# Projections token by token instead of channel by channel, with gates loaded by DMA

### Which function is being tuned?

```python
# first block; m holds shift, scale and gate, one row of C per sequence
m = silu(mod) @ w_ada + b_ada
h = _self_attn(_ln(x) * (1 + sc_msa) + sh_msa, w_qkv, b_qkv, w_so, b_so)     # ends in o @ w_so + b_so
x = x + h * g_msa
h = _topk_cross_attn(_ln(x) * (1 + sc_mca) + sh_mca, context, ...)           # ends in o @ w_co + b_co
x = x + h * g_mca
u = (_ln(x) * (1 + sc_mlp) + sh_mlp) @ w_m1 + b_m1
x = x + (silu(u[..., :HID]) * u[..., HID:] @ w_m2 + b_m2) * g_mlp
# second block
combined = concatenate([nx, evidence, anchor], -1)
router_probs = softmax(combined @ router_W + router_b)                       # 3 experts
routed = sum(expert_out * router_probs[..., None], -2)
out = x + sigmoid(silu(combined @ gate_w1 + gate_b1) @ gate_w2 + gate_b2) * (routed @ out_w + out_b)
```

### What does the change do?

The two attention output projections and the second MLP layer take the activations as the stationary operand and the weights as the moving one, so that their products come out with tokens on the partitions. Their biases come in through one more matmul each, from a table of bf16 parts (`bias_parts`, `row_of`) that the last layer used already. The gates are computed with sequences on the partitions in setup, written to DRAM, and loaded for each group and gate with a broadcast over the partitions, into one of two slots (512 KB a load). VectorE multiplies the product with the gate and adds the residual. The three transposes back are gone. The router's four products are written to four partition ranges of 32 and summed after the transpose. The order of some steps and the table `BESIDE` are new; the first half of the MLP's hidden values is halved in ScalarE's copy instead of in the gate.

```diff
@@ -73,10 +74,10 @@
 STAGE_A = (
     [("q", 1), ("k", 1), ("first_scores", 0)]
     + attention_steps(0)
-    + [("k", 2), ("project", 1), ("v", 2), ("residual", 1), ("ln", 2), ("turn_x", 2), ("q", 2),
+    + [("k", 2), ("project", 1), ("residual", 1), ("ln", 2), ("v", 2), ("turn_x", 2), ("q", 2),
        ("first_scores", UNITS)]
     + with_next(attention_steps(1), (12, 19, 22, 26, 29))
-    + [("v_next", 0), ("project", 2), ("v_next", 1), ("residual", 2)]
+    + [("v_next", 0), ("project", 2), ("residual", 2), ("v_next", 1)]
 )
...
@@ -90,9 +91,9 @@
 
 
 
-BESIDE = [1, 1, 1, 0, 1, 0, 2, 1, 0, 2, 1, 0, 0, 1, 1, 1, 2, 0, 3, 1, 0, 1, 2, 0, 2, 2, 0, 1, 0, 1, 1, 0, 0,
-          2, 2, 0, 2, 5, 0, 2, 3, 2, 0, 3, 3, 1, 2, 1, 1, 4, 2, 4, 0, 1, 3, 0, 0, 1, 0, 2, 0, 1, 2, 0, 1, 0,
-          0, 0, 0, 1, 0, 0]
+BESIDE = [1, 1, 0, 1, 0, 0, 2, 1, 0, 2, 1, 0, 2, 1, 0, 1, 2, 0, 3, 1, 0, 2, 1, 0, 0, 1, 3, 1, 0, 1, 0, 0, 1, 2,
+          1, 2, 2, 2, 3, 1, 2, 2, 1, 2, 3, 2, 2, 1, 2, 3, 3, 2, 1, 1, 1, 1, 0, 1, 0, 1, 2, 1, 0, 1, 3, 0, 0, 0,
+          0, 0, 0, 0]
 
...
@@ -356,6 +357,11 @@
             b, n = B_USE[name, i]
             return b, FIRST_67 + (r - 1) * B_COUNT[b] + n
 
+        def gate_use(i, r):
+
+            u = 3 * r + i
+            return u % 2, 16 * (u // 2 + 1)
...
+            sp.dma_start(gates_d[:, :, :], gate_rows[:, :, :]).then_inc(R["gates_kept"], 16)
+            sp.wait_ge(R["gates_kept"], 16)
+
+            def load_gate(i, r):
+                u = 3 * r + i
+                sp.dma_start(gate_of[:, u % 2, :, :], gates_d[G * r:G * r + G, i, :].unsqueeze(0).to_broadcast([P, G, C]))\
+                    .then_inc(R[f"gate_loaded{u % 2}"], 16)
+
+            load_gate(0, 0)
+            load_gate(1, 0)
+
             def after(use):
...
@@ -445,8 +465,13 @@
                 now[0] = r
                 with_a, with_b = r < NG, r > 0
                 if with_a:
+                    if with_b:
+                        after(use_b("down", 1))
+                        load_gate(1, r)
+                    after(use_a("y1", 1))
+                    load_gate(2, r)
                     if r + 1 < NG:
-                        after(use_a("r1", 1))
+                        sp.wait_ge(R["x1_ready"], 4 * r + 2)
...
@@ -464,6 +489,9 @@
                     for b in range(G):
                         sp.wait_ge(R["summed"], G * (r - 1) + b + 1)
                         sp.dma_start(out_d[r - 1, b], mix[:, b, :]).then_inc(s_out, 16)
+                if r + 1 < NG:
+                    after(use_a("y2", 1))
+                    load_gate(0, r + 1)
 
...
+                    for j in range(4 * k, 4 * k + 4):
                         for kk in range(KC):
-                            last = mm(ps[:, m % 4 * B:(m % 4 + 1) * B], w_ada[:, kk, m * P:(m + 1) * P],
+                            last = mm(ps[:, j % 4 * B:(j % 4 + 1) * B], w_ada[:, kk, ADA[j] * P:(ADA[j] + 1) * P],
                                       siluT[:, kk, :], start=kk == 0, stop=kk == KC - 1)
+                elif name == "gates":
+                    for i in range(2 * k, min(2 * k + 2, N_GATES)):
+                        for kk in range(KC):
+                            last = mm(ps[0:B, i % 2 * C:(i % 2 + 1) * C], siluT[:, kk, :],
...
@@ -724,14 +759,16 @@
                                   w[:, kk, c0:c0 + C], start=kk == 0, stop=kk == KC - 1)
                 last.then_inc(f, 1)
 
-            def turn_back(names, source, fill):
+            def to_tokens(names, k, fill, row, weight, source):
 
                 for p in range(2):
                     ps, f = fill((names, p))
+                    pe.wait_ge(R["o_ready"], 2 * G * now[0] + (k - 1) * G + 2 * p + 2)
                     for b in range(2):
-                        for c in range(KC):
-                            last = nc.tensor.transpose(ps[:, b * C + c * P:b * C + (c + 1) * P],
-                                                       source[:, c, (2 * p + b) * P:(2 * p + b + 1) * P], ident[:, :])
+                        o, at = ps[:, b * C:(b + 1) * C], (2 * p + b) * P
+                        mm(o, row_of[:, row, :], bias_parts[:, :], start=True, stop=False)
+                        for kk in range(KC):
+                            last = mm(o, source[:, kk, at:at + P], weight[:, kk, :], start=False, stop=kk == KC - 1)
                     last.then_inc(f, 1)
 
...
-                    has(use_a(f"y{k}", 0))
-                    has(use_a(f"y{k}", 1))
-                    turn_back(f"r{k}", yT[k], fill_a)
+                    to_tokens(f"y{k}", k, fill_a, *((R_SO, w_so) if k == 1 else (R_CO, w_co)), oT)
 
...
@@ -804,21 +836,20 @@
                         last = mm(ps[:, :], w_m1[:, kk, c0:c0 + P], hB[:, kk, :], start=kk == 0, stop=kk == KC - 1)
                     last.then_inc(f, 1)
                 elif name == "mlp_down":
-                    m, quarter = k // 4, k % 4
+                    p, quarter = k // 4, k % 4
                     if quarter == 0:
-                        fill_b(("down", m))
-                    b = use_b("down", m)[0]
-                    for kk in (2 * quarter, 2 * quarter + 1):
-                        if m == 0:
+                        fill_b(("down", p))
+                    bk = use_b("down", p)[0]
+                    b, half = quarter // 2, quarter % 2
+                    o, at = bank[bk][:, b * C:(b + 1) * C], (2 * p + b) * P
+                    if half == 0:
+                        mm(o, row_of[:, R_M2, :], bias_parts[:, :], start=True, stop=False)
+                    for kk in range(4 * half, 4 * half + 4):
+                        if k < 2:
                             has(use_b("b", kk))
-                        last = mm(bank[b][:, :], w_m2[:, kk, m * P:(m + 1) * P], hidden[:, kk, :],
-                                  start=kk == 0, stop=kk == MC - 1)
+                        last = mm(o, hidden[:, kk, at:at + P], w_m2[:, kk, :], start=False, stop=kk == MC - 1)
                     if quarter == 3:
-                        last.then_inc(filled[b], 1)
-                elif name == "residual_b":
-                    has(use_b("down", 0))
-                    has(use_b("down", 1))
-                    turn_back("r3", hB, fill_b)
+                        last.then_inc(filled[bk], 1)
                 elif name == "query":
                     ps, f = fill_b(("query", k))
                     if k == 0:
...
@@ -857,15 +888,13 @@
                         if kk >= KC:
                             has(use_b("evidence", kk - KC))
                         source = hB if kk < KC else evT
-                        last = mm(ps[0:E, :], w_r[:, kk, :], source[:, kk % KC, :], start=kk == 0,
-                                  stop=kk == 2 * KC - 1)
+                        last = mm(ps[32 * kk:32 * kk + 32, :], w_r[:, kk, :], source[:, kk % KC, :], start=True, stop=True)
                     last.then_inc(f, 1)
                 elif name == "router_turn":
                     ps, f = fill_b(("router", 1))
                     has(use_b("router", 0))
                     for b in range(G):
-                        last = nc.tensor.transpose(ps[:, b * E:(b + 1) * E], logitT[:, b * P:(b + 1) * P],
-                                                   ident[0:E, 0:E])
+                        last = nc.tensor.transpose(ps[:, b * P:(b + 1) * P], logitT[:, b * P:(b + 1) * P], ident[:, :])
                     last.then_inc(f, 1)
                 elif name in ("expert_x", "expert_v"):
                     w, c0 = (w_e1, k * P) if k < EC else (w_g1, (k - EC) * P)
...
@@ -1051,8 +1083,6 @@
                     copy_turned(k)
                 elif name == "last_b":
                     copy_inverse(k // 2)
-                elif name == "project":
-                    modulated(yT[k][:, 0, :], use_a(f"y{k}", 0), (GA1, GA2)[k - 1], (GB1, GB2)[k - 1], now[0])
 
             def step_b(name, k):
...
@@ -1066,11 +1096,8 @@
                     if k >= 2:
                         use = use_b("b", k - 2)
                         act.wait_ge(drained[use[0]], use[1] + 1)
-                    f_(z[:, k % 2, :], ps[:, :], ACT.Identity, bias=b_m1[:, k:k + 1])
+                    f_(z[:, k % 2, :], ps[:, :], ACT.Identity, scale=0.5, bias=b_m1h[:, k:k + 1])
                     f_(th[:, k % 2, :], ps[:, :], ACT.Tanh, scale=0.5, bias=b_m1h[:, k:k + 1]).then_inc(d, 1)
-                elif name == "mlp_down" and k % 4 == 3:
-                    m = k // 4
-                    modulated(hB[:, m, :], use_b("down", m), GA3 + m, GB3 + m, now[0] - 1)
                 elif name == "query":
                     copied(qs[:, k, :], use_b("query", k))
...
@@ -1087,12 +1114,11 @@
                 elif name == "router":
                     ps, d = take(use_b("router", 0))
                     for b in range(G):
-                        last = f_(logitT[:, b * P:(b + 1) * P], ps[0:E, b * P:(b + 1) * P], ACT.Identity,
```

(160 more changed lines are left out.)

13 lines of the change are left out of this document (2 added, 11 removed).

### What does the profiler show before the change?

The page is one execution under the profiler, slowest core; times in us unless marked ns, Lnnn a source line. Parts: engine busy times, 40 slices in busy tenths (PEclk is TensorE's granted clock), DMA queues, the critical chain, the costliest instruction groups (busy, mean ns, idle before and its releaser), DMA issues.

```text
span 3721.8 us, 54714 instructions
## 1 busy us (share of the span) xinstructions
PE 3450.4 (93%) x17304; PEld 2011.3 (54%) x17304; DVE 2398.8 (64%) x11486; ACT 1967.6 (53%) x5952; POOL 167.1 (4%) x270
## 2 busy tenths in 40 slices
PE   6779999999999999999999999999999999999978
PEld 5445655556555465655546565555656555565535
DVE  1574948668494765848577584866749486684832
ACT  3445565554555555465555556555455655545523
POOL 0000000000000000000000000000000000000000
PEclk6889999999999999999999999999999999999989
DMA  6000000000000000000000000000000000000000
GB/s 189 23 1 24 5 2 24 7 24 7 13 14 4 23 7 23 7 7 21 4 23 7 23 7 6 20 5 23 7 24 5 2 24 7 24 7 5 11 3 6
DMA packets 51387, 61.90 MB, mean 17 GB/s; under 512 B 13305, under 2 KB 43676, under 8 KB 50588
## 3 DMA queue, kind: packets, MB, share of 16 engines
q1 hardware_dynamic: 51100, 58.42, 4.7%
HBM read 33.25 MB, written 8.39 MB: 11 GB/s over the span
## 4 chain that ended last, share of the span: by engine, by line
PE 63%; DVE 19%; issue 9%; ACT 7%; SPq 1%; POOL 1%; DVEq 0%; POOLq 0%; ACTq 0%
PE bank L877 21%; PE bank L804 10%; PE bank L701 6%; PE bank L814 6%; PE score L652 5%; PE score L664 4%; DVE left L1209 3%; DVE left L1219 3%; PE bank L686 3%; DVE prob L1229 2%; DVE top L1206 2%; DVE top L1216 2%; ACT prob L1001 2%; PE bank L723 2%; PE bank L860 2%
## 5 line engine op out<-in xcount | busy, mean ns | idle before, releaser
L1001 ACT ACTIVATE prob<-score,neg_max 128x128 f32<-128x128 f32 x2048 | 655.6, 377 | 521.3 <-DVE neg_max L1212 447.6
L804 PE MATMUL bank<-hB,w_m 128*128 128x512 f32 x1024 | 475.3, 603 | 16.0 <-ACT hB L985 9.8
L892 PE MATMUL bank<-w_e,hidden 128*128 128x256 f32 x1536 | 361.3, 380 | 21.2 <-DVE xnb L1378 21.2
L877 PE MATMUL bank<-hB,w_e 128*128 128x512 f32 x768 | 365.7, 598 | 0.0
L877 PE MATMUL bank<-xnb,w_e 128*128 128x512 f32 x768 | 362.5, 594 | 0.0
L1016 ACT ACTIVATE probT<-score 128x1024 f32<-128x1024 f32 x256 | 263.9, 1031 | 157.8 <-PE score L664 157.8
L1102 ACT ACTIVATE z<-bank,vectors 128x128 f32<-128x128 f32 x896 | 257.7, 379 | 164.6 <-PE bank L877 153.2
L664 PE MATMUL score<-ident,prob 128*128 128x128 f32 x2048 | 273.6, 278 | 61.9 <-DVE prob L1229 59.7
L664 PEld LDWEIGHTS score<-ident,prob 128*128 128x128 f32 x2048 | 240.9, 143 | 165.7 <-issue 81.3
L652 PE MATMUL score<-kM,qT 32*128 32x256 f32 x2048 | 302.3, 407 | 13.5 <-ACT probT L1016 8.2
L892 PEld LDWEIGHTS bank<-w_e,hidden 128*128 128x128 f32 x1536 | 276.9, 190 | 65.6 <-DVE xnb L1378 25.3
(11 more groups left out here) (191 smaller groups left out, 4907.0 us busy)
## 6 DMA issues: line engine op xcount, KB each, us to landing
x_in<-in_x SPq DMA_DIRECT2D x16, 512.0 KB, 3.9
ctx_a<-in_ctx SPq DMA_DIRECT2D x16, 512.0 KB, 4.0
ctx_b<-ctx_a SPq DMA_DIRECT2D x16, 512.0 KB, 2.9
ctxT_b<-ctxT_a SPq DMA_DIRECT2D x16, 512.0 KB, 3.7
out<-xnb SPq DMA_DIRECT2D x64, 128.0 KB, 1.7
w_ada<-in_L_xcond_w_ada SPq DMA_DIRECT2D x1, 2304.0 KB, 8.8
w_m<-in_L_xcond_w_m SPq DMA_DIRECT2D x1, 2048.0 KB, 13.9
e<-in_L_xcond_e_w SPq DMA_DIRECT2D x3, 512.0 KB, 7.2
```

The lines of the kernel that those rows point to most:

```text
L804: last = mm(ps[:, :], w_m1[:, kk, c0:c0 + P], hB[:, kk, :], start=kk == 0, stop=kk == KC - 1)
L877: last = mm(bank[b][:, :], w[:, k0 + kk, c0:c0 + P], source[:, kk, :], start=k0 + kk == 0, stop=k0 + kk == 2 * KC - 1)
L892: mm(o, hidden[:, j, k * P:(k + 1) * P], w, start=j == chunks[0], stop=False)
L1001: last = f_(prob[:, k % 2, j, :], score[:, k % 2, j, :], ACT.Exp, scale=float(D) ** -0.5, bias=neg_max[:, k % 2, j:j + 1], **kw)
```

### How long did it take before?

| what | value |
|---|---|
| time, median of 3 | 3711.72 us (3704.84 to 3716.74) |
| the profiled execution's own time | 3723.92 us |
| its span in the trace | 3721.8 us |
| TensorE busy | 3450.4 us, 93% of the span |
| VectorE busy | 2398.8 us, 64% |
| ScalarE busy | 1967.6 us, 53% |
| GpSimd busy | 167.1 us, 4% |
| mean granted TensorE clock, share of full | 0.975 |

### What happened to the run time?

Run time went down by 3.7%.

The changed kernel takes 3575.79 us (median of 4; before 3711.96 us, median of 4), a ratio of 0.9627 with a 95% interval of 0.9600 to 0.9653: 136 us or 3.7% faster. One of the four runs, at 4316 us, lay in a disturbed state with a mean granted clock of 0.77 and is left out of the ratio; the other three have a median of 3574.32 us. The profiled execution took 3566.8 us, its span is 3565.0 us.

The account below looks back on a forecast made before the run. TensorE was taken to bound the fifteen mixed rounds; 3.0 - 1.3 + 1.6 + 1.6 = 4.9 us a round, 74 us in fifteen, plus about 2 us from setup and the end, gave 3636 us, range 3592 to 3685.

Parts of the forecast that it names:

- the new order of steps: VectorE's hand-off after a product gets 1.4 us longer, but the value product and the query lie behind it: nothing booked.
- a way to end slower: New table leaves longer VectorE chains uncovered: three hand-offs, 3 us idle TensorE each, 3773 us; chance of slower 0.08.
- Turn-back transposes: On TensorE, three sets of eight transposes back go, 0.99 us a set: 3.0 us a round saved.
- Bias products: On TensorE, twelve bias products come in, each delaying the next product by 0.11 us: 1.3 us a round added.
- Router: Its products run side by side, falling from 3.7 to about 1.1 us; less a longer logits wait, net 1.6 us saved.
- The waits ahead of the turn-backs: TensorE's waits before the three sets of transposes back go: 0.77 us and about 0.4 in each other, 1.6 us.
- the wait for the logits: In the router, TensorE's 1.29 us wait for ScalarE grows by about 1 us, as earlier copies are no longer hidden.
- twice as many products of 256 columns: TensorE's products themselves should not change: sixteen records of 256 columns take 3.62 us, eight of 512 some 3.7.
- the gate loads cost nothing: The loads of the gates for VectorE's multiply are issued long before their use and cost nothing.

### Why the prediction fell short

The forecast was 3636 us (3592 to 3685), 76 us faster; the kernel came to 3575.79 us, 136 us faster and 16 us below the range. The way was right: TensorE sets the length of a mixed round (one that has an attention group beside a dense group), and the change takes work and waits off it. The sum was 4.9 us a round, and the round got 8.99 us shorter, 219.92 to 210.93 us. The step that failed is the one on the new order of steps. The prediction read that the order puts the value product and the query over VectorE's longer hand-off, "so I book nothing", and it counted the new table only as a way to end slower. That the longer hand-off costs nothing held; that the new order and the new table save nothing did not.

- What the sum left out, first and largest: the table of which stage's step follows which, 2.87 us a round. The changed kernel with the old table takes 3611.3 us, so the table is worth 35.5 us of the 136; the kernel before with the new table takes 3667.28 us, 45 us less than without it. It does so without a change of work: of the 2.87 us, 2.23 are waits of TensorE. It lowers TensorE's wait for VectorE's selection of the 16 best keys from 60.8 to 39.8 us over the run, and the one for the copied attention weights from 12.5 to 0.8 us, while the wait in the expert mix grows from 21.8 to 31.7 us.
- Second: the wait for the layer norm after the first attention, 1.77 us a round before. It is gone in the changed kernel even with the old table. By the order of the steps, the residual now follows the projection without the turn-back between, and the value product and the query lie over the chain. With the value product moved behind the transpose that needs the layer norm, the kernel took 3688.39 us, 112.6 us more: TensorE waited 5.06 us in each round and then ran at half clock for a while. So this order is what keeps the longer VectorE chain free of cost. No run undoes the new hand-off alone, nor ScalarE's lighter load (1864.7 us busy, 1967.6 before), and the new table alone also takes this wait away in the kernel before. So its price is read from the trace and not from a run.
- The terms for work held. Turn-back transposes: forecast 3.0 us a round, 3.38 by the trace; put back as work that nothing waits for, they cost 35.2 us, 2.63 a round. Bias products: forecast 1.3 us, 1.44 by the trace; without them the kernel takes 3550.15 us, 25.6 us less. Router: forecast 1.6 us net, 1.66 measured by putting the old router back, 22.8 us in all.
- The waits ahead of the turn-backs were forecast at 1.6 us a round, and 1.59 are gone. But the turn-backs had hidden another wait: the value step behind the MLP's turn-back now waits 1.11 us more a round for ScalarE's copy of the probabilities, with the old table as with the new. Net, this term is worth some 0.5 us, so that its number came out is luck.
- Inside the router's term two errors cancelled, which is luck too. The products fell to 1.8 us, not 1.1, because the last of them waits for ScalarE's copy of the evidence; and the wait for the logits, which was to grow by 1 us, did not (1.29 to 1.32 us). The trace shows products into different ranges of 32 columns starting 0.01 us apart, each 0.6 us long. The Trainium skill, TensorEngine Tiling (Array Packing), Key Properties, says that different tiles can run matmuls in parallel, and the trace agrees.
- That twice as many products of 256 columns cost what those of 512 do held: the MLP's second layer took 14.03 us a round before and 14.12 after. That the gate loads cost nothing held too: each landed at least 56 us before its use, and no instruction waited for one.

So the main cause of the 136 us is TensorE's shorter round, 219.92 to 210.93 us: 8.99 us, of which 2.87 are the table's and 6.12 the rest of the change's. Of the 6.12, the trace of the changed kernel with the old table gives 3.38 us to turn-backs and 1.63 to router products, less 1.30 for bias products and 0.15 for the wider transpose of the logits, and 1.93 to waits: 1.77 for the layer norm and 1.59 ahead of the turn-backs, less 1.11 ahead of the value step and some 0.3 in smaller ones. Some 0.6 us lie in stretches whose work did not change, and no run isolates them. Waits fell by 4.17 us in all, 10.55 to 6.38, where the sum had counted on 1.6 less and 1 more.

### What carries over to other kernels?

When two streams of work share one engine's program, the order in which they are merged is a term of its own: time it alone, in the old kernel and in the new, before crediting the rest of a change. A link taken out of a chain between engines also removes waits elsewhere and uncovers others that it had hidden, so count all waits of a round, not only those next to the edited lines. Charge a short overlapped instruction by how much it delays its successor, not by its busy row: a bias product has a row of 0.27 us here and costs 0.11.

### What did the runs show of the hardware?

With the value product moved behind the layer norm's transpose, a TensorE wait of 5.06 us cost more than itself: the granted clock fell within it and was 0.50, or 1.2 GHz, for at least 4.8 us behind it, so that two groups took 2.6 us longer (1.97 + 5.31 us against 1.04 + 3.60). Behind these two groups it was back at 1.00 (1866.60 to 1870.00 us). The kernel before had a smaller case of it, a stretch after waits of 1.77 and 0.78 us in which its evidence products took 3.24 us, where the changed kernel took 2.05 at full clock. Two stretches of the kernel before, the one that ends in the wait of 0.78 us and the evidence products behind it: from and to, length, TensorE's busy time (records), granted clock, DMA share, GB/s.

```profile
1893.84:1896.70 2.86, 1.99 (x13) 1.00 0.00 0
1896.76:1899.90 3.14, 3.14 (x16) 0.59 0.00 0
```

The Trainium skill, TensorE: Matmul & The Clock Gate, Part 1, says that "the default state is throttled, and activity releases the throttle"; these rows agree, since the lower clock stands behind idle time and the full clock behind work. In the changed kernel the same products ran at 1.00, but products of the expert mix grew from 20.86 to 21.51 us a round: in eight of the fourteen rounds they run at half clock for a while behind a longer wait for VectorE (one such stretch: 2118.40 to 2121.80 us, TensorE busy throughout, granted clock 0.51). The mean granted clock over the fourteen rounds is 1.00 before and after, so the clock explains little of the gain itself.
